# Where the mask products of an expert stand among TensorE's products

## The diff under test

Both mask pairs of a unit now stand in `low_in`, one behind the other. The products for banks 2 and 1 open their banks (`start=True`), and the base products of these banks add to them. `base_masks` is gone. Ahead of the loop, units 0 and 1 have their base products in another order: unit 0's second and third bank come behind its low rank, and unit 1's second bank behind its own.

```diff
-                    masks(n, 0, out_bank(n, 0), 0, False)
-                    masks(n, 1, bank(OUT_A), 3, True).then_inc(a_full, 1)
+                    masks(n, 0, out_bank(n, 0), 0, False, False)
+                    masks(n, 1, bank(OUT_A), 3, False, True).then_inc(a_full, 1)
+                    masks(n, 0, out_bank(n, 2), 2, True, False)
+                    masks(n, 1, out_bank(n, 1), 1, True, False)
...
-                                          start=(t + k == 0), stop=False)
+                                          start=(i == 0 and t + k == 0), stop=False)
...
-                def masks(n, half, dst, i, last):
+                def masks(n, half, dst, i, first, last):
                     r = slice(64 * half, 64 * half + PARTS)
                     return pe.matmul(dst, WM[n // NCH % 2][r, i * P:(i + 1) * P], WT[n // NCH % 2][r, cols_of(n)],
-                                     start=False, stop=last)
-
-                def base_masks(n):
-                    masks(n, 0, out_bank(n, 2), 2, False)
-                    masks(n, 1, out_bank(n, 1), 1, False)
+                                     start=first, stop=last)
...
-                base(0, range(3))
+                base(0, (0,))
                 pe.wait_ge(wm_read, 1)
                 masks_ready(0)
                 low_in(0)
-                base_masks(0)
+                base(0, (1, 2))
                 pe.wait_ge(sh_added, 2 * NCH - 1)
                 pe.wait_ge(p0_done[0], 1)
-                base(1, (0, 1))
+                base(1, (0,))
                 mix(0)
                 low_in(1)
-                base(1, (2,))
-                base_masks(1)
+                base(1, (1, 2))
...
                         base(n + 2, (1, 2))
-                        base_masks(n + 2)
                     down(n, 0)
```

## The program it belongs to

```python
soft = jax.nn.softmax(jnp.where(flat == 0, -1000000000.0, flat), axis=-1)
def _fused_linear(x, W, qa, qb, scale, w):
    out = x @ W.T
    a = jnp.einsum('th,krh->tkr', x, qa)
    b = jnp.einsum('tkr,khr->tkh', a, qb)
    return out + scale[None, :] * jnp.einsum('tkh,tk->th', b, w)
def expert(muW, gW, gqa, gqb, gs, uW, uqa, uqb, us, dW, dqa, dqb, ds, w):
    xe = x + w @ muW.T
    gate = jax.nn.silu(_fused_linear(xe, gW, gqa, gqb, gs, w))
    up = _fused_linear(xe, uW, uqa, uqb, us, w)
    return _fused_linear(gate * up, dW, dqa, dqb, ds, w)
```

## Where the time went without the edit

| what | value |
|---|---|
| time, median of 3 runs (lowest to highest) | 943.37 us (943.14 to 945.63) |
| time of the profiled execution, and its span | 941.63 us, 939.8 us |
| TensorE busy in the span (PE) | 861.3 us, 92% |
| VectorE (DVE), ScalarE (ACT), GpSimd (POOL) busy | 585.0, 416.5, 142.0 us |
| base products, L1710, 3 groups of 192 | 66.5, 59.8 and 59.6 us busy |
| mask products, L1724, from first to last start | 529.0 to 919.5 us |

### One profiled run, no edit

The page is one execution under the profiler, slowest core; times in us unless marked ns, Lnnn a source line. Parts: engine busy times, 40 slices in busy tenths (PEclk is TensorE's granted clock), DMA queues, the critical chain, the costliest instruction groups (busy, mean ns, idle before and its releaser), DMA issues.

```text
span 939.8 us, 14272 instructions
## 1 busy us (share of the span) xinstructions
PE 861.3 (92%) x5612; PEld 581.1 (62%) x5612; DVE 585.0 (62%) x1276; ACT 416.5 (44%) x705; POOL 142.0 (15%) x209
## 2 busy tenths in 40 slices
PE   3688999999999998875899999999999999999997
PEld 2344555555555555543577667777777777777776
DVE  2777676767677767742984366564657565656654
ACT  1446676767676767752361132222223222222321
POOL 1412121212121212000521011110202020111100
PEclk9899999999999999995999999999999999999999
DMA  5400100000000000002203400313122130403002
GB/s 160 135 29 1 29 1 29 1 29 1 29 1 1 2 1 1 2 1 81 62 6 86 116 29 17 74 45 74 45 55 63 27 92 1 101 17 74 1 15 75
DMA packets 20900, 37.87 MB, mean 40 GB/s; under 512 B 3964, under 2 KB 14844, under 8 KB 19804
## 3 DMA queue, kind: packets, MB, share of 16 engines
q1 hardware_dynamic: 20684, 35.85, 14.3%
q10 hardware_dynamic: 144, 1.05, 0.3%
HBM read 33.48 MB, written 3.41 MB: 39 GB/s over the span
## 4 chain that ended last, share of the span: by engine, by line
PE 46%; DVE 5%; ACT 1%; DMA 1%; issue 0%; SPq 0%; DVEq 0%
PE psum L1710 15%; PE psum L1769 11%; PE psum L1701 5%; PE psum L1749 3%; PE psum L1740 3%; PE psum L1742 3%; PE psum L1724 2%; PE psum L1683 2%; PE psum L1668 1%; PE psum L1693 1%; DVE xhi L1995 1%; DMA SHW<-in_sh_up_gateT 1%; DVE shh L2054 0%; DVE left L2014 0%; DVE top L2010 0%
## 5 line engine op out<-in xcount | busy, mean ns | idle before, releaser
L1107 ACT ACTIVATE s_PT<-psum 128x1024 f32<-128x1024 f32 x128 | 132.5, 1035 | 55.7 <-PE psum L951 54.2
L1274 DVE TENSOR_REDUCE s_mx<-psum 128x2 f32<-128x514 f32 x128 | 88.2, 689 | 55.0 <-PE psum L965 54.1
L2123 DVE SCALAR_TENSOR_TENSOR x<-psum,sums,x 128x256 f32<-128x256 f32 x128 | 56.0, 479 | 69.7 <-PE psum L1769 68.7
L1896 ACT ACTIVATE sg<-psum 128x512 f32<-128x512 f32 x32 | 19.1, 598 | 154.8 <-PE psum L1742 154.8
L1275 DVE TENSOR_REDUCE s_mx<-psum 128x2 f32<-128x510 f32 x128 | 86.7, 677 | 0.0
L965 PE MATMUL psum<-s_KT,s_QX 49*128 49x512 f32 x256 | 64.3, 499 | 21.8 <-DVE s_mx L1275 19.5
L1043 PE MATMUL psum<-s_PT,s_Vx 128*17 128x256 f32 x1280 | 78.6, 392 | 1.1 <-ACT s_PT L1107 1.1
L1022 PE MATMUL psum<-wkv,s_ctxT 128*128 128x512 f32 x160 | 77.7, 620 | 1.9 <-ACT s_Vx L1144 1.5
L1710 PE MATMUL psum<-xhi,W1hi 128*128 128x512 f32 x192 | 66.5, 427 | 0.0
L965 PEld LDWEIGHTS psum<-s_KT,s_QX 49*128 49x128 f32 x256 | 24.0, 184 | 68.6 <-DVE s_mx L1275 34.7
L1914 ACT ACTIVATE awhi<-aw 128x512 fp32r<-128x512 f32 x32 | 20.2, 632 | 97.2 <-DVE aw L2094 97.2
(11 more groups left out here) (210 smaller groups left out, 1656.0 us busy)
## 6 DMA issues: line engine op xcount, KB each, us to landing
WB<-w_dram SPq DMA_DIRECT2D x14, 512.0 KB
s_ctxT<-in_ctxT SPq DMA_DIRECT2D x8, 640.0 KB, 3.9
W<-in_w1T SPq DMA_DIRECT2D x8, 512.0 KB, 3.5
DW<-in_downT SPq DMA_DIRECT2D x8, 256.0 KB, 9.7
out<-x SPq DMA_DIRECT2D x8, 256.0 KB, 2.1
x<-in_x SPq DMA_DIRECT2D x1, 1536.0 KB, 11.1
WT<-wp_dram SPq DMA_DIRECT2D x14, 96.0 KB
wkv<-in_wkvT ACTq DMA_DIRECT2D x1, 1024.0 KB
```

The costliest lines, as they stand in the source:

```text
L1107: act.activation(PT[:, u % 8, :, :, :].rearrange("p a k n -> p (a k n)"), pair(1), ACT.Exp).then_inc(s_free, 1)
L1274: dve.tensor_reduce(mx[:, qt, 2 * hp:2 * hp + 2, 0:1], s_[:, :, 0:IMG], AX, ALU.max)
L2123: ins = dve.scalar_tensor_tensor(x1[:, t, :], y_bank(n, half)[:, (i % 2) * D:(i % 2 + 1) * D], sums[:, t, f:f + 1], x1[:, t, :], ALU.mult, ...
```

## On the chip

Run time went down by 1.1%.

| | before | after |
|---|---|---|
| median (lowest to highest), runs made side by side | 943.14 us (940.2 to 945.63), 7 runs | 933.31 us (930.25 to 937.21), 7 runs |
| profiled execution, its span | 941.63, 939.8 us | 931.98, 930.1 us |
| PE busy in the span | 861.3 us | 852.4 us |

The ratio of the times is 0.9892, with a 95% interval of 0.9864 to 0.9919: the kernel became about 1.1% faster, some 10 us.

The account below looks back on a forecast made before the run. The prediction took TensorE to bound the kernel where the change acts; about 0.3 us saved in each of 31 units, 9.2 us in all, gave 934.2 us, range 932.3 to 937.0.

Parts of the forecast that it names:

- That TensorE is the bound, so that its saving comes off the end.: From 560 to 900 us TensorE is busy 340.00 of 340.00 us, in order, so savings there shorten the end.
- The price of an excursion, about 0.3 us above that of a pair that joins another.: In units after the first, a separate mask pair costs some 0.5 us, a joining one 0.21 us.
- That a pair is cheap because it joins another.: Unit 0's four mask products together take 0.53 us to the next product, against 0.32 for one pair.
- That no new wait eats the gain.: No wait takes the saving back; rival: VectorE late, 0.4 us in 31 units, near 947 us; slower chance 0.02.
- The sum.: About 0.3 us saved in each of 31 units, 9.2 us in all, ending at 934.2 us.

## Review

### Why the prediction was right

The forecast was 934.2 us, within 932.3 to 937.0; 933.31 us was measured, against 943.14 us before (ratio 0.9892, 0.9864 to 0.9919). The main cause is the one it named. TensorE, which bounds the experts' part, loses time whenever it leaves full-height products (all 128 rows) for products on split rows (two side by side, each on half the rows) and comes back; call that an excursion. The mask products, bf16 and 48 rows high, go in such pairs, two for each unit of one expert and 512 tokens. With the second pair behind the first, each unit but the first has one excursion less: a unit's step, from one start of `low_down` to the next, fell from 12.39 to 12.10 us.

- **That TensorE is the bound, so that its saving comes off the end.** Right. From 560 to 900 us it is busy for all 340 us at a granted clock of 1.00, before and after.
- **The price of an excursion, about 0.3 us above that of a pair that joins another.** Right for this place: 30 steps became 8.72 us shorter, 0.29 us each. Its rows, not rounded, give 0.32 us (0.10 + 0.32 + 0.11 for a pair apart, less 0.21 for one that joins), or 9.9 us in 31 units; rounding to 0.3 brought the sum nearer to the measured time, and no reason was given for it. Nor is the price a constant. With the pair that opens its banks moved ahead of the low rank's products, so that it stands apart there, a unit took 0.34 us more than in the changed kernel. With the products of `mix` (it adds the weighed low rank, in pairs on split rows and in full-height products) made to alternate between the two kinds, each of two further excursions in a unit took 0.40 us: at 0.3 us each that kernel would be 19 us above the changed one, where the steps say 25 us (32 x 0.79) and the medians 30.0 us.
- **That a pair is cheap because it joins another.** Right, and neither its place nor the opening of its banks brings the gain. With the pair that opens its banks kept far from `down`, the second layer, but apart, the kernel took 945.72 us; with the pair joined to the split products of the mix, where it opens nothing, 930.39 us; the kernel before, run beside these two, took 941.99 us.
- **That no new wait eats the gain.** Right in the loop, where TensorE waits for nothing between 560 and 900 us, before or after. The prediction held that between a low rank's result and its mix the same base products stand as before, so that VectorE and ScalarE only lose 0.3 us of slack. That was wrong for the first two units, and in the kernel's favour: unit 1's mix waited 0.6 us for the low part of its weighed low rank, and that wait is gone, since 12 base products now stand between the two and not 6. The sum did not have this term. The line of it in the view of TensorE's waits before, which the same view of after no longer has:

```profile
PE psum L1740 <- DVE awlo L2098: 0.6, 1, 0.6
```

- **The sum.** The two profiled spans differ by 9.7 us, near the 9.2 us forecast, but not term by term. The loop gave 8.72 us. From the first base product to the first `low_down`, 17.15 us became 16.36 us, 0.79 us less, where unit 1's excursion and the wait fall. Before the experts, 1.2 us were lost (first base product at 523.23 and 524.43 us), in a part that the change does not touch. Behind the last `low_down`, 1.39 us were gained, by the clock: after a wait of 2.41 us that both have, TensorE ran at a mean granted clock of 0.58 for 4 us before (0.50, the level of 1.2 GHz, from 930 to 932 us), and at 1.00, the level of 2.4 GHz, after. The wait in the timelines of before and after:

```profile
928.97 0.76 PE L1769 MATMUL psum<-DWhi,hhi 128*128 128x256 f32 x2 [2.41 <-DVE hlo L2084]
```

```profile
920.67 0.47 PE L1767 MATMUL psum<-DWhi,hhi 128*128 128x256 f32 x2 [2.41 <-DVE hlo L2080]
```

The first of these windows is of before, the second of after (length, busy time of PE, PEld, DVE, ACT and POOL, granted clock, DMA share, GB/s):

```profile
928.00:932.00 4.00, 3.03 (x14) 3.06 (x15) 2.35 (x6) 0.63 (x1) 0.00 (x0) 0.58 0.20 66
```

```profile
920.00:924.00 4.00, 3.33 (x28) 3.36 (x29) 3.01 (x7) 0.63 (x1) 0.00 (x0) 1.00 0.19 66
```

These last two terms are those of two executions, and nearly cancel; they belong to no theory of the change. That the total came so near is therefore in part luck; the 0.29 us of each step is not.

The Trainium skill, page "TensorEngine Tiling (Array Packing)", section "Key Properties", says that changing the tiling mode drains TensorE, and sets a change of tile alone apart from it. The traces agree as to the cost: 0.20 us is lost at each turn between split rows and full height when the mix alternates, while masks of 48 rows that join products of 64 rows add only 0.12 us to their group.

What stays open is how the price is made up. Going into the masks costs 0.10 us and going into the mix's split products or back to full height in the alternating mix 0.20 us; the weight loads that come next take 92 to 94 ns for a mask and 183 to 188 ns for the others. That fits a load that can't begin under the products of the other kind. By the same account, as an estimate, masks at the head of the mix would add 0.21 us less 0.10 us, since the shorter load then stands at the turn: 0.11 us, where 0.12 us was measured. But no run changed the length of a load alone.

### What to carry to other kernels

Where products on a part of TensorE's rows stand among full-height ones, count the excursions and not the products: here each cost 0.3 to 0.4 us above a place in a group, while a pair that joined another on split rows added 0.1 to 0.2 us. Look first for a group that already works on split rows and move the small products there; the order of accumulation into a bank, and which product opens it, can be chosen freely for that. The idle time ahead of weight loads that is put down to "issue", and its count, show many of the excursions in a profile: ahead of the masks' loads 22.2 us in 63 places before and 11.3 us in 32 after. They don't show all: in the changed kernel the loads of the mix's split products are idle in 2 places for 32 units, the two where products of 512 columns and not of 256 stand ahead.

### What the runs showed of the hardware beyond that

Masks of 48 rows placed directly ahead of the mix's products of 64 rows were cheaper than behind the other masks: a unit's step was 12.00 us against 12.10 us.

After the same wait of 2.41 us near the end, the granted clock fell in one execution (mean 0.58 over 4 us, then 0.99) and stayed at 1.00 in another: in this tail alone, that made 1.4 us between kernels whose tails hold the same products. All five traced kernels have this wait; the clock fell about the end of it in two (the kernel before, and the one with the alternating mix) and stayed at 1.00 in three.
